# A graph layer's attention scores: the query bias's share summed per source row

## The edit

With the bias, a score is the sum over a head's columns of (projection + bias) x key. The change splits it. In stage B, right after a tile's key is evicted, VectorE multiplies the key by the query bias and reduces it per head; the 8 sums are stored behind the value, together with 8 ones, in a scratch row that grows from 1024 to 1040 numbers. In stage C the projection is multiplied with the gathered key straight from TensorE's bank, reduced per head, and the 8 gathered sums are added. The ones that stage C held in its buffers now come with the gather.

```diff
+KVW = 2 * D + 2 * H
...
-        kv = nc.dram_tensor("kv_scratch", (EP, 2 * D), f32).ap()
+        kv = nc.dram_tensor("kv_scratch", (EP, KVW), f32).ap()
...
                 if real(tau - 4):
                     wait(eng, bv_v, tau - 3)
-                    eng.dma_start(kv[bass.ds(P * (tau - 4), P), D:2 * D], v_out[b]).then_inc(b_v[b], 16)
+                    eng.wait_ge(g_ones, 2)
+                    wait(eng, bv_kb, tau - 3)
+                    eng.dma_start(kv[bass.ds(P * (tau - 4), P), D:KVW], v_out[b]).then_inc(b_v[b], 16)
...
+            for r in range(2):
+                eng.memset(v_out[r][:, D:D + H], 1.0).then_inc(g_ones, 1)
...
-                    gather(kv_rows[t % KR][:, 0:2 * D], kv, ts[:, t:t + 1], EP, c_kv[b])
+                    gather(kv_rows[t % KR], kv, ts[:, t:t + 1], EP, c_kv[b])
...
                     eng.scalar_tensor_tensor(k_out[b], banks[5][:, :], descale[:, 1:2], bk_sb[:, :],
                                              ALU.mult, ALU.add).then_inc(bv_k, 1)
+                    eng.wait_ge(bv_k, t + 1)
+                    wait(eng, bv_kb, t)
+                    eng.tensor_tensor(qs, k_out[b], bq_sb[:, :], ALU.mult).then_inc(bv_kq, 1)
+                    eng.wait_ge(bv_kq, t + 1)
+                    wait(eng, b_v[b], dma_count(t - 2, b))
+                    eng.tensor_reduce(v_out[b][:, D + H:D + 2 * H], qs.rearrange("p (h d) -> p h d", h=H),
+                                      AX.X, ALU.add).then_inc(bv_kb, 1)
                 if real(tau - 1):
                     t = tau - 1
                     wait(eng, bs_rstd, t + 1)
...
                     if t < NT - 1:
+                        wait(eng, c_kv[b], dma_count(t + 1, b))
                         eng.tensor_copy(va[(t + 1) % KR][0:1, D:D + H], den_bank[0:1, :])
...
                     wait(eng, cp_q, t + 1)
-                    eng.scalar_tensor_tensor(qs, banks[1][:, :], descale[:, 0:1], bq_sb[:, :],
-                                             ALU.mult, ALU.add).then_inc(cv_q, 1)
-                    wait(eng, cv_q, t + 1)
                     wait(eng, c_kv[q], dma_count(t, q))
-                    wait(eng, cv_a, t)
-                    eng.tensor_tensor(ks, kv_rows[t % KR][:, 0:D], qs, ALU.mult).then_inc(cv_ks, 1)
+                    wait(eng, cv_ks, t)
+                    eng.scalar_tensor_tensor(ks, banks[1][:, :], descale[:, 0:1], kv_rows[t % KR][:, 0:D],
+                                             ALU.mult, ALU.mult).then_inc(cv_q, 1)
...
                     eng.tensor_reduce(a_sb[q][:, :], ks.rearrange("p (h d) -> p h d", h=H), AX.X, ALU.add)\
+                       .then_inc(cv_ks, 1)
+                    wait(eng, cv_ks, tau)
+                    eng.tensor_tensor(a_sb[q][:, :], a_sb[q][:, :], kv_rows[(tau - 1) % KR][:, KVW - H:KVW], ALU.add)\
                        .then_inc(cv_a, 1)
```

More of the change, by code:

```diff
@@ L224, in gnn_kernel @@
         late_rows = WA[:, 0:3].rearrange("p w k d -> p (w k d)")
-        kv_rows = [base[b][:, 0:2 * D + H] for b in range(2)] +\
-            [late_rows[:, r * (2 * D + H):(r + 1) * (2 * D + H)] for r in range(KR - 2)]
+        kv_rows = [base[b][:, 0:KVW] for b in range(2)] +\
+            [late_rows[:, r * KVW:(r + 1) * KVW] for r in range(KR - 2)]
         va = [r[:, D:2 * D + H] for r in kv_rows]
-        k_out, v_out = [r[:, :] for r in xg], [vw_f[:, b * (D + H):b * (D + H) + D] for b in range(2)]
+        k_out, v_out = [r[:, :] for r in xg], [vw_f[:, b * EP // 4:b * EP // 4 + D + 2 * H] for b in range(2)]
         vw = [vw_f[:, b * (D + H):(b + 1) * (D + H)] for b in range(2)]
@@ L232, in gnn_kernel @@
         oT = [hs_o[:, b, :] for b in range(2)]
-        y0 = (KR - 2) * (2 * D + H)
+        y0 = (KR - 2) * KVW
         y = [late_rows[:, y0 + r * D:y0 + (r + 1) * D] for r in range(YR)]
@@ L311, in gnn_kernel @@
             sem("b_" + n) for n in "mom log rstd nb hs Ts hTs_hi hTs_lo kp vp k v".split())
+        bv_kq, bv_kb = sem("bv_kq"), sem("bv_kb")
         b_k, b_v, g_look = sems("b_kd"), sems("b_vd"), sem("g_look")
@@ L571, in _ @@
             for r in range(KR):
-                eng.memset(va[r][:, D:D + H], 1.0).then_inc(g_ones, 1)
+                eng.memset(kv_rows[r][:, 2 * D:KVW], 1.0).then_inc(g_ones, 1)
+            eng.wait_ge(g_ones, 2 + KR)
             for t in range(SRC_EARLY):
@@ L1248, in step_b @@
                     wait(eng, b_v[q], dma_count(t - 2, q))
-                    eng.scalar_tensor_tensor(v_out[q], banks[6][:, :], descale[:, 2:3], bv_sb[:, :],
+                    eng.scalar_tensor_tensor(v_out[q][:, 0:D], banks[6][:, :], descale[:, 2:3], bv_sb[:, :],
                                              ALU.mult, ALU.add).then_inc(bv_v, 1)
@@ L1349, in step_c @@
                 if real(tau - 1):
-                    wait(eng, cv_ks, tau)
+                    wait(eng, cv_q, tau)
                     wait(eng, cp_aT, tau - 2)
                     eng.tensor_reduce(a_sb[q][:, :], ks.rearrange("p (h d) -> p h d", h=H), AX.X, ALU.add)\
+                       .then_inc(cv_ks, 1)
+                    wait(eng, cv_ks, tau)
+                    eng.tensor_tensor(a_sb[q][:, :], a_sb[q][:, :], kv_rows[(tau - 1) % KR][:, KVW - H:KVW], ALU.add)\
                        .then_inc(cv_a, 1)
@@ L1356, in step_c @@
                     if t == 0:
-                        eng.wait_ge(g_ones, KR)
                         for r in range(2):
```

## The computation

```python
q = (s @ Wq.T + bq).reshape(M, H, Dh)
kv = (s @ Wkv.T + bkv).reshape(M, H, 2 * Dh)
k, v = (kv[..., :Dh], kv[..., Dh:])
src, tgt = (edge_index[0], edge_index[1])
a = jnp.einsum('ehc,ehc->eh', q[tgt], k[src]) * scale
a_max = jax.ops.segment_max(a, tgt, num_segments=M)
ex = jnp.exp(a - a_max[tgt])
denom = jax.ops.segment_sum(ex, tgt, num_segments=M)
attn = ex / denom[tgt]
o_msg = attn[..., None] * v[src]
o = jax.ops.segment_sum(o_msg, tgt, num_segments=M)
return o.reshape(M, C) @ Wo.T + bo
```

## The kernel as it stood

| what | before |
|---|---|
| time, median of 3 runs (lowest to highest) | 691.73 us (684.99 to 692.87) |
| the profiled execution's own time | 681.4 us |
| its span | 679.6 us |
| TensorE busy, share of the span | 491.2 us, 72% |
| VectorE busy | 460.4 us, 68% |
| GpSimd busy | 345.9 us, 51% |
| ScalarE busy | 227.4 us, 33% |
| chain that ended last, by engine | TensorE 36%, VectorE 13%, ScalarE 4% |

### Its profile

One profiled execution on the slowest core, in us unless ns is written; L12 is line 12 of the kernel. 1 busy time (PEld: TensorE's weight loads), 2 busy tenths in 40 slices (PEclk: granted clock), 3 DMA queues, 4 the chain that ended last, 5 costly groups with the idle time before them and its releaser, 6 DMA issues.

```text
span 679.6 us, 7989 instructions
## 1 busy us (share of the span) xinstructions
PE 491.2 (72%) x2180; PEld 274.3 (40%) x2180; DVE 460.4 (68%) x1242; ACT 227.4 (33%) x489; POOL 345.9 (51%) x316
## 2 busy tenths in 40 slices
PE   5789147365455660658989988973699999999972
PEld 2746025253343540324444444431244444444430
DVE  7457446566366657485777777663889999999850
ACT  0645123132233364323334344411233333333210
POOL 2444655573333237583536667605767666665110
PEclk9989657786778685697999999986899999999996
DMA  6665689978977747985955554714544444332100
GB/s 137 222 218 187 201 230 264 253 173 196 212 186 189 178 145 201 306 256 161 314 169 162 173 157 125 263 66 143 158 149 149 145 126 126 117 122 92 41 27 9
DMA packets 54477, 114.67 MB, mean 169 GB/s; under 512 B 21124, under 2 KB 22040, under 8 KB 53646
## 3 DMA queue, kind: packets, MB, share of 16 engines
q1 hardware_dynamic: 37154, 72.53, 36.1%
q0 software_dynamic: 17280, 41.63, 21.2%
HBM read 67.75 MB, written 52.02 MB: 176 GB/s over the span
## 4 chain that ended last, share of the span: by engine, by line
PE 36%; DVE 13%; ACT 4%; issue 3%; DMA 1%; POOL 0%; DVEq 0%; POOLq 0%
PE bank L902 15%; PE bank L979 10%; PE bank L994 3%; PE bank L921 3%; ACT hs_o L720 2%; PE bank L913 2%; DVE st L1278 2%; DVE xg L1285 2%; ACT hs_o L738 2%; DVE near L1226 1%; PE bank L960 1%; PE bank L938 1%; DVE XO L1274 1%; PE bank L923 1%; DVE rstd L1235 1%
## 5 line engine op out<-in xcount | busy, mean ns | idle before, releaser
L902 PE MATMUL bank<-WT,hT 128*128 128x512 f16 x480 | 113.1, 387 | 8.6 <-issue 7.1
L979 PE MATMUL bank<-WA,hs_o 128*128 128x512 f32 x160 | 75.7, 617 | 2.8 <-ACT hs_o L738 1.2
L902 PEld LDWEIGHTS bank<-WT,hT 128*128 128x128 f16 x480 | 46.8, 100 | 61.6 <-issue 13.7
L335 POOL TENSOR_TENSOR base<-base,bo_rot 128x1024 f32<-128x1024 f32 (+1 forms) x20 | 46.6, 2330 | 46.5 <-DMA base<-x_dram 46.5
L902 PE MATMUL bank<-WT,M 128*128 128x512 f16 x240 | 60.5, 406 | 6.8 <-DVE M L1371 6.5
L335 DVE TENSOR_TENSOR base<-base,bo_rot 128x1024 f32<-128x1024 f32 x20 | 24.5, 1224 | 55.7 <-DMA base<-x_dram 55.7
L490 POOL DMA_INDIRECT psort_scratch<-Pt,rank_s x20 | 20.1, 1007 | 74.5 <-DVE Pt L1126 73.9
L877 PE MATMUL bank<-ident,hd 128*128 128x128 f32 x20 | 7.8, 391 | 67.5 <-DVE hd L1118 67.5
L979 PEld LDWEIGHTS bank<-WA,hs_o 128*128 128x128 f32 x160 | 29.4, 193 | 34.5 <-issue 29.8
L485 POOL DMA_INDIRECT XO<-x_dram,sx_i x20 | 23.4, 1171 | 31.6 <-DVE XO L1264 27.8
L902 PEld LDWEIGHTS bank<-WT,M 128*128 128x128 f16 x240 | 24.8, 109 | 35.0 <-issue 14.3
(11 more groups left out here) (251 smaller groups left out, 1295.1 us busy)
## 6 DMA issues: line engine op xcount, KB each, us to landing
base<-x_dram SPq DMA_DIRECT2D x39, 512.0 KB, 4.9
out_dram<-base SPq DMA_DIRECT2D x39, 512.0 KB, 5.3
Pt<-psort_scratch SPq DMA_DIRECT2D x20, 256.0 KB, 3.2
x1c_scratch<-XO SPq DMA_DIRECT2D x20, 256.0 KB, 3.6
kv_scratch<-xg SPq DMA_DIRECT2D x20, 256.0 KB, 2.8
kv_scratch<-vw_f SPq DMA_DIRECT2D x20, 256.0 KB, 3.4
XO<-drec_scratch SPq DMA_DIRECT2D x1, 2542.0 KB, 13.2
XO<-skey_scratch SPq DMA_DIRECT2D x1, 1271.0 KB, 11.6
```

The costliest lines, as they stand in the source:

```text
L335: eng.tensor_tensor(v, v, bo_rot[:, 0:w].unsqueeze(1).broadcast_to([P, k, w]), ALU.add)\
L902: last = eng.matmul(bank[:, :], h_parts[:, a, k * C:(k + 1) * C], w_parts[:, w, c, k, :], start=(k == 0 and i == 0), stop=(k == 3 and i == 2))
L979: last = eng.matmul(banks[7][:, :], oT[q][:, k * C:(k + 1) * C], wo_sb[:, k, :], start=(k == 0), stop=(k == 3))
```

## A guess before measuring

The prediction took the chain of waits through VectorE to bound the sums' stage and TensorE the attention stage. It summed 691.7 + 27 - 2 = 717 us and predicted 716 us, range 702 to 736.

## Timing with the edit

Change in run time: +4.5%.

With the change the kernel takes 727.43 us, the median of four runs (716.24 to 734.89), against 689.47 us for the kernel before beside it (684.99 to 692.87). The ratio is 1.0447, with a 95% interval of 1.0297 to 1.0598: slower, by 0.0447 x 689.47 = 31 us. Two of the four executions with the change, 734.89 us and the profiled one of 731.04 us, ran at a lower granted clock and are left out of the ratio. In the profiled one the sums' stage starts 13.3 us later than before, after work that the change hardly touches, so the two traces are compared stage by stage and not by their spans.

A forecast was written before the change was run, and what follows sets the result against it.

The forecast's parts named there:

- a product and a reduction on the loop of the sums' stage: Sums' stage, VectorE's list before the Newton steps: a 0.73 us product and a 0.69 us reduction add 1.42 us per tile.
- 19 rounds: Sums' stage: some 19 tiles on the loop, each 1.42 us longer, add 27 us.
- 2 us of gain in the attention stage: Attention stage: a 0.73 us VectorE product per tile goes, but TensorE has only 2.2 us idle to give back.
- the small addition and the semaphores as nearly free: Attention stage: one small addition of eight columns stands against the removed product; semaphores are taken as free.
- The longer rows as free: Stores and gathers: the extra columns are taken as free.
- 735 us case: Sums' stage: TensorE's longer pauses cost it its full clock, and the kernel takes 735 us or more.
- The prediction's rival: Sums' stage: the pair fits VectorE's 2.4 us idle per tile without delaying the normalised row; 690 us; within 2%: 0.12.

## Review

### Why the prediction was right in the main and wrong in one term

The prediction said 716 us, with a range of 702 to 736, and slower by over 2% with a chance of 0.85. The kernel took 727.43 us against 689.47; by the ratio, 1.0447 x 689.47 = 720 us.

- **The main cause: a product and a reduction on the loop of the sums' stage.** Each round of that stage, one per tile, runs through VectorE's key eviction to the Newton steps, and the change puts a product and a reduction between them. The prediction put 0.73 + 0.69 = 1.42 us on the round for this pair. Measured: the round went from 8.14 to 9.56 us. That it fits to 0.01 us is in part luck: the product took 0.69 us there and not 0.73, and the reduction started 0.73 us after it because it waits for its output. With the pair alone put into the kernel before, the round was 9.56 us too and the ratio 1.0449 (1.0354 to 1.0545); with the product moved behind the Newton steps and the reduction into a wait one step later, the round was 8.15 us again. So it is the place, not the work: VectorE had 2.4 us idle per round, elsewhere.
- **How many rounds.** The prediction counted 19 rounds, 27 us; the stage grew by 29.3 us in the trace. The eleven steady rounds grew by 1.4 us each, as counted. That the slow first five fit as well is in part luck: they grew from 54.3 to 61.4 us together, but singly by anything from -3.7 to +4.5 us, and the mean granted clock in them was 0.79 against 0.85; what is the clock's share there and what the pair's isn't separated. The rest over the sum lies in two late rounds at a lower clock, told below.
- **The step that failed: 2 us of gain in the attention stage.** The prediction took TensorE's 2.2 us of idle time as what a VectorE freed of one product per tile can give back, and the small addition and the semaphores as nearly free. The stage became 3.6 us longer: 170.8 us against 167.2. With the addition left out the steady round was 8.68 us against 8.76 before, 0.08 us of gain, and the whole stage 166.8 us, so even without it the 2 us did not come. And the addition reads what the reduction has just written, so the weighted value and the mask behind it started 0.29 us later, and mask and TensorE had been ready at the same moment before. The round became 8.99 us. VectorE, with 7% idle time on average before, had no slack at this place.
- **The longer rows as free.** The prediction put nothing on the 16 numbers more in each stored and gathered row. In the steady rounds the runs show nothing either: with the longer rows kept and the pair moved, the sums' round was 8.15 us, and with them kept and the small addition left out, the attention round was shorter than before. But the kernel with the pair moved took 8.4 us more than the one before, of which some 4 us are not accounted for.
- **TensorE's clock.** The prediction's 735 us case, that longer pauses cost TensorE its full clock in the sums' stage, came only in small part: with TensorE 76% busy instead of 90% the granted clock was 1.00 over 93 us in the middle of the stage, and 0.92 over all of it against 0.95 before. The Trainium skill, "TensorE: Matmul & The Clock Gate", Part 1, says that "the default state is throttled, and activity releases the throttle"; the trace agrees for these 93 us, in which the activity kept the higher level, 2.4 GHz.
- **The way out that wasn't.** The prediction's rival, that the product and the reduction slide into VectorE's idle time and the kernel takes 690 us, needed another order of the list. VectorE works its list in order, and where the change puts the pair, ScalarE's normalised row `hs_o` waits behind it: it started 3.89 us after the row's moments, where it was 2.48. Moved, the pair did find that idle time.

The Trainium skill, "VectorE: DVE Perf Modes", Rules for kernel authors, advises for chained operations to lower their number and not the semaphores. Its section The DRAIN you can't avoid has eight copies take the same time with a semaphore after each as with one after the last: the semaphore "costs nothing extra here". The trace differs for operations that depend on each other: behind a reduction of 0.69 us an operation that doesn't read its output started 0.61 us after the reduction's start, one that reads it 0.72 us after it. Here the measurement decides.

### What to carry to other kernels

Work given to an engine that idles part of the time costs its full time if it is put into the in-order list between a link of the loop and the next; look in the chain of waits for the steps on either side of the place, and put it behind the last instruction that somebody waits for. And where two engines are ready at the same moment, taking work from one of them gains almost nothing, while a tiny dependent instruction in its list shows in every round.

### What the runs showed that was not expected

The small addition of the eight gathered sums in the attention stage: 0.17 us by its own record, 0.31 us of the round with it against without it (8.99 against 8.68 us). It waits for the reduction's output, and the weighted value behind it starts 0.90 us after the reduction's start, where it was 0.61.

A fall of the clock that the pauses alone do not explain. Near the end of the sums' stage the changed kernel had two rounds of 10.81 and 10.77 us. Its busy time in two stretches there (us long, then PE, PEld, DVE, ACT, POOL with counts, clock, DMA share, GB/s):

```profile
447.00:457.00 10.00, 7.74 (x38) 3.85 (x37) 7.42 (x20) 3.37 (x8) 7.59 (x8) 1.00 0.32 110
457.00:468.00 11.00, 9.09 (x37) 4.12 (x35) 7.31 (x19) 3.37 (x8) 8.05 (x12) 0.84 0.80 269
```

The kernel before with the product and the reduction alone put in, at its own last rounds:

```profile
435.00:445.00 10.00, 7.74 (x39) 3.96 (x38) 7.12 (x19) 3.36 (x8) 7.77 (x8) 1.00 0.34 118
445.00:455.00 10.00, 7.74 (x38) 3.84 (x37) 7.42 (x20) 3.36 (x8) 7.81 (x12) 1.00 0.81 266
```

With the same round, the same 7.74 of 10 us of TensorE ahead of it and the same burst of transfers, one kernel's granted clock fell to a mean of 0.84, so that part of the stretch ran at the lower level of 1.2 GHz, and the other's stayed at 1.00. The changed kernel without the small addition had the fall as well (0.84). It came in the two kernels that have the pair on the loop and the longer rows, and not in the two with only one of these, each traced once. Some 2.5 us hang on it; what sets it off is open.
